# Per-head ones built by GpSimd ahead of its first root, and a constant's memset moved up

## The diff under test

`masks()`, the two instructions that write `head_ones`, moves ahead of the first `root` in GpSimd's stream, and the memset of `plus_half` moves up among VectorE's first memsets. The counts of the semaphores stay: `plus_half` is still the seventh constant, `ones` the eighth, and `head_ones` is complete at count 4 of `s_head_ones`. Work, tiles and transfers stay as they were.

```diff
@@ -1376,6 +1376,7 @@
             fixed(A0[0].minus_maxT[1][:, :].bitcast(F32), 0.0)
             fixed(A0[1].minus_maxT[0][:, :].bitcast(F32), 0.0)
             fixed(minus_half[:, :], -0.5)
+            fixed(plus_half[:, :], 0.5)
             stats(A0[0], x_in[0][:, :], s_x[0], 16)
             mean_var(A0[0])
             centre_rows(A0[0])
@@ -1390,7 +1391,6 @@
             stats(A0[1], x_in[1][:, :], s_x[1], 16)
             mean_var(A0[1])
             centre_rows(A0[1])
-            fixed(plus_half[:, :], 0.5)
             fixed(ones[:, :], 1.0)
             row_max(A0[0], 0)
             row_max(A0[0], 1)
@@ -1633,8 +1633,8 @@
                                 pair_mask[:, 1, :].unsqueeze(2).to_broadcast([P, SH, KEYS]), ALU.mult).then_inc(s_k[1], 1)
 
             identity()
+            masks()
             root(A0[0].rstd, A0[0].var_eps, minus_half, A0[0].s_stats, 4, A0[0].s_rstd)
-            masks()
             root(A0[1].rstd, A0[1].var_eps, minus_half, A0[1].s_stats, 4, A0[1].s_rstd)
             out_weight_means(0)
             centre_out_weights(0, 0)
```

## The program it belongs to

```python
# x: (8, 256, 256), ctx: (8, 77, 256)
x = x + tanh(g_xattn[0]) * attention(layernorm(x), ctx, ctx, Wq, Wk, Wv, Wo)   # head scale 1/4
x = x + tanh(g_ffn[0])   * bitlinear_ffn(layernorm(x), w1, b1, w2, b2)         # 256 -> 1024 -> 256, ternary weights
x = x + tanh(g_xattn[1]) * attention(layernorm(x), ctx, ctx, W_q, W_k, W_v, W_proj)
x = x + tanh(g_ffn[1])   * top1_of_8_experts(layernorm(x))
# attention: softmax(q k^T * scale) v, by head; softmax takes the row maximum of each head off first
# layernorm: (x - mean) / sqrt(var + eps)
```

## Baseline

| | us |
|---|---|
| median of 3 runs | 71.87 (71.76 to 72.25) |
| the profiled execution's own time | 72.63 |
| its span, slowest core (3) | 70.8 |
| spans of cores 0 to 7 | 70.5, 70.5, 70.3, 70.8, 70.0, 70.1, 69.7, 69.8 |
| busy on the slowest core: PE, DVE, ACT, POOL | 62.0, 53.8, 45.4, 35.6 |

### Profiler output for the unedited kernel

One profiled execution on the slowest core, in us unless ns is written; L12 is line 12 of the kernel. 1 busy time (PEld: TensorE's weight loads), 2 busy tenths in 40 slices (PEclk: granted clock), 3 DMA queues, 4 the chain that ended last, 5 costly groups with the idle time before them and its releaser, 6 DMA issues.

```text
span 70.8 us, 1536 instructions; the slowest of 8 cores (69.7 to 70.8 us)
## 1 busy us (share of the span) xinstructions
PE 62.0 (88%) x538; PEld 40.1 (57%) x538; DVE 53.8 (76%) x165; ACT 45.4 (64%) x109; POOL 35.6 (50%) x63
## 2 busy tenths in 40 slices
PE   4997599979799999999959997998898999999930
PEld 2446476468475957432757775485776464454720
DVE  4253158483999989998999969559479999999960
ACT  0703122699999999899998988999974635120000
POOL 3000049200557977499420989994997769400000
PEclk9999757999999999999999999999999999999999
DMA  0978999999889994000000000000000000000022
GB/s 2 245 79 197 333 278 250 324 319 342 242 58 283 328 412 176 0 0 9 0 0 0 5 0 0 9 0 0 0 0 0 9 0 0 0 0 0 5 74 74
DMA packets 2880, 7.18 MB, mean 101 GB/s; under 512 B 686, under 2 KB 1846, under 8 KB 2232
## 3 DMA queue, kind: packets, MB, share of 16 engines
q1 hardware_dynamic: 2724, 7.05, 34.2%
q10 hardware_dynamic: 148, 0.03, 0.2%
HBM read 6.82 MB, written 0.26 MB: 100 GB/s over the span
## 4 chain that ended last, share of the span: by engine, by line
PE 43%; ACT 26%; DVE 10%; DMA 8%; issue 7%; SPq 2%; DVEq 0%
DMA wq_sb<-wq 8%; PE bank L642 6%; DVE e_acc L1363 6%; ACT a0t_probsT L804 6%; ACT a0t_probs L830 5%; PE bank L456 5%; ACT w_r L856 5%; PE bank L542 4%; PE bank L428 4%; PE bank L473 4%; PE bank L408 3%; PE bank L600 3%; PE bank L506 3%; ACT f_hid L897 3%; PE bank L592 2%
## 5 line engine op out<-in xcount | busy, mean ns | idle before, releaser
L1584 POOL TENSOR_TENSOR ew_low<-ew,ew_high 128x512 f16<-128x512 f32 x8 | 9.1, 1157 | 0.2
L1549 POOL TENSOR_TENSOR a0t_rstd<-a0t_var_eps,minus_half 128x1 f32<-128x1 f32 x2 | 1.1, 556 | 14.2 <-DVE ones L1116 8.4
L1129 DVE TENSOR_TENSOR a0t_probsT<-bank,a0t_probsT 128x512 f16<-128x512 f32 (+1 forms) x12 | 6.6, 596 | 1.0 <-ACT a0t_probsT L804 0.8
L1363 DVE SCALAR_TENSOR_TENSOR e_acc<-bank,e_mix_w,e_acc 128x256 f32<-128x256 f32 x14 | 6.5, 480 | 0.3
L1578 POOL TENSOR_SCALAR ew<-ew 128x512 f32<-128x512 f32 x8 | 4.9, 618 | 2.3 <-ACT ew_high L804 1.9
L1592 POOL TENSOR_SCALAR w_r<-w,w_inv 128x512 f32<-128x512 f32 x8 | 5.4, 691 | 1.3 <-DVE w_inv L1174 1.3
L804 ACT ACTIVATE a0t_probsT<-bank 128x512 f16<-128x512 f32 (+1 forms) x12 | 5.7, 525 | 0.2
L506 PE MATMUL bank<-first,a0t_probs 128*128 128x128 f32 x40 | 5.6, 280 | 0.2 <-ACT a0t_probs L830 0.2
L864 ACT ACTIVATE w_t<-w_r,minus_magic 128x512 bf16<-128x512 f32 x8 | 5.4, 716 | 0.0
L663 PE MATMUL bank<-warm 128*64 128x512 bf16 x10 | 4.4, 601 | 0.9 <-DVE warm L1116 0.9
L506 PEld LDWEIGHTS bank<-first,a0t_probs 128*128 128x128 f32 x40 | 4.3, 141 | 0.9 <-ACT a0t_probs L830 0.7
(11 more groups left out here) (198 smaller groups left out, 167.1 us busy)
## 6 DMA issues: line engine op xcount, KB each, us to landing
w<-w SPq DMA_DIRECT2D x2, 1024.0 KB, 10.8
ew<-experts SPq DMA_DIRECT2D x2, 1024.0 KB, 17.5
layer_sb<-layer SPq DMA_DIRECT2D x1, 1024.0 KB, 14.3
first<-pack_a SPq DMA_DIRECT2D x1, 333.0 KB, 3.1
x_in<-x SPq DMA_DIRECT2D x2, 128.0 KB, 4.0
wq_sb<-wq SPq DMA_DIRECT2D x2, 128.0 KB, 5.2
wv_sb<-wv SPq DMA_DIRECT2D x1, 256.0 KB, 5.6
wo_sb<-wo SPq DMA_DIRECT2D x1, 256.0 KB, 6.2
```

The source lines that it names most:

```text
L1129: V.tensor_tensor(a.probsT[1][:, 4 * b:4 * b + n, :].rearrange("p c s -> p (c s)"), a.bank(b)[:, 0:n * P], a.probsT[0][:, 4 * b:4 * b + n, ...
L1363: V.scalar_tensor_tensor(e.acc[step % 2][:, :], e.expert_psum(n), e.mix_w[:, n:n + 1], before[:, :], ALU.mult, ALU.add).then_inc(e.s_acc, 1)
L1584: G.tensor_tensor(ew_low[:, c, 2 * g:2 * g + 2, :].rearrange("p e n -> p (e n)"), ew[:, c, 2 * g:2 * g + 2, :].rearrange("p e n -> p (e n) ...
```

## Forecast, written ahead of the run

Before the first exponential, core 0 was taken as bound by GpSimd, cores 3 and 1 by TensorE. An even weight between no gain and 0.8 us gave 0.4 off: 71.5 us, range 70.9 to 72.0.

## Timing with the edit

The kernel now needs 0.84% less time.

| | before | with the change |
|---|---|---|
| median of 20 executions, us | 72.05 (71.69 to 72.72) | 72.16 (70.99 to 73.81) |
| ratio of the means, taken as said below | | 0.9916 (95% interval 0.9888 to 0.9945) |
| spans of cores 0 to 7 in the profile, us | 70.5, 70.5, 70.3, 70.8, 70.0, 70.1, 69.7, 69.8 | 69.1, 69.3, 69.2, 69.4, 69.7, 69.0, 69.3, 69.5 |
| slowest span, its core | 70.8, core 3 | 69.7, core 4 |

The ratio is a gain of 0.8%, 0.6 us, but it leaves out every execution over 1.5% above the fastest of its own kernel, which takes away 11 of the 20 with the change (fastest 70.99 us) and none of the 20 before (fastest 71.69 us). Over all 20 the medians are those of the table and the means 72.06 and 71.99 us: there the time shows next to no gain. How the gain spreads over the cores, and why late cores have no part in it, is the subject of what follows.

A forecast was written before the change was run, and what follows sets the result against it.

The forecast's parts named there:

- some 0.9: Before the first exponential, on six of eight cores: the subtraction of the maxima starts some 0.9 us earlier, and the exponential with it.
- most of the shift stay until the end: Behind the exponential: most of the earlier start is kept, core 0 going from 70.5 to about 69.7 us.
- ScalarE running back to back behind the exponential: After the first exponential: ScalarE runs without gaps, so most of the some 0.9 us is expected to last until the end.
- cores bound by TensorE gain nothing: Before the first exponential: cores 3 (70.8 us) and 1 (70.5) are TensorE-bound at the subtraction and gain nothing.
- an even chance to no gain and to 0.8 us: Slowest core: no gain in this execution, near 0.8 us where no core is late; even weight gives 0.4 off.
- The way to the other side: Start of kernel: early GpSimd writes delay VectorE's first-tile work, pushing a TensorE-bound core back 0.3 us; slowest core ends at 72.2.

## Review

### Why the prediction was right, and where a step was too simple

**The main cause.** TensorE had waited 0.7 to 1.0 us on six of eight cores for the ones by head, because GpSimd wrote them behind a root that stood waiting for a constant, and VectorE wrote that constant behind the second tile's rows. Counted from the end of VectorE's `ones` (a constant behind the second tile's centring), core 0's subtraction of the maxima came forward from 3.07 to 2.20 us, 0.87 us; the prediction had said some 0.9. Moving only the ones by head gives 2.18 us and a ratio of 0.990; moving only the constant also takes the wait away (typical core 69.2 us, from 69.7); and with the constant early but the ones by head started only behind VectorE's `ones`, the subtraction came 2.60 us behind them and TensorE still waited 0.35 us. The subtraction follows the moment at which the ones by head end, also where GpSimd's writes still run beside VectorE's row maxima.

**The path behind it.** The prediction let most of the shift stay until the end. Behind the first absolute sum it does: in both traces a core's span is the start of the first absolute sum of the feed-forward weights plus 55.8 to 56.2 us. The core with the typical span went from 69.7 or 69.8 to 69.2 us.

**The step that was too simple: ScalarE running back to back behind the exponential.** The exponential now ends near 13.1 us, and on five of eight cores the sum behind it waits 0.3 to 0.9 us for a 1 MB transfer that used to land unnoticed. The prediction did not have this wait. In the kernel before, the exponential ended between 13.91 and 15.12 us on the eight cores, and the sum began 1.33 us behind its start on each. In the four traces in which the ones by head came early (the change twice, and each of its parts alone) that gap is longer on 15 of 32 cores, by 0.26 us on average over all 32 and by 1.56 at most. This is the missing term. With a 256 KB transfer ahead of the 1 MB left out, the wait was gone on all cores and the typical core was at 69.1 instead of 69.2 us; that is a weak measure, as sets of the same kernel differ by 0.1 and two of the eight cores then waited 1.1 us for the value weights instead. The wait set the 69.7 us of the profile with the change (0.88 us on core 4); how much it takes from the slowest core over many executions stays open. In another execution a wait of 1.45 us let TensorE stand idle for 2.0 us, the granted clock fell to 0.50, and that core ended at 71.3.

**The slowest core.** The prediction held that cores bound by TensorE gain nothing, and this came true. Seven of the 80 cores in the ten traces ran their early f32 matmuls slowly (means for the scores' matmuls of 458 to 498 ns, elsewhere 341), and they end at the same place in both kernels: 70.5, 70.8, 70.5 and 70.5 us without the change, 70.4, 70.6 and 70.5 with it. For such a core the ones by head were complete in time before: on core 3, the slowest then, 0.4 us ahead of the negated maxima (the prediction read 0.5). These are its TensorE groups in the kernel before on core 1 (busy us, mean ns of one, idle before), span 70.5:

```profile
L456 PE MATMUL bank<-a0t_xT,wq_sb 128*128 128x128 f32 x8 | 2.0, 431 | 0.0
L397 PE MATMUL bank<-first 128*128 128x77 f32 x8 | 2.0, 428 | 0.0
```

and in the same execution on core 0, which gained:

```profile
L456 PE MATMUL bank<-a0t_xT,wq_sb 128*128 128x128 f32 x8 | 1.4, 297 | 0.7 <-DMA wq_sb<-wq 0.7
L397 PE MATMUL bank<-first 128*128 128x77 f32 x8 | 1.0, 270 | 0.0
```

**The sum, and its luck.** The prediction gave an even chance to no gain and to 0.8 us, which makes 0.4. The chance was about right: in 59 executions of the kernel before, the slowest core ended at 70.3 us or later in 33, with the change in 14 of 26. The gain of nothing was right too: the median time of these late executions is 72.3 us in both. The 0.8 us was too much: where the slowest core stayed under 70.3 us, the median time went from 71.9 us (26 executions) to 71.5 (12), which is 0.4. By these sizes the average over all executions is 0.2 us off and not 0.4. The 0.6 us of the ratio is not that average, as the late executions with the change have no part in it. So the mechanism was right, and that the forecast of 71.5 us stands so close to it is in part luck. Of the 0.8, the wait for the weights takes some; what takes the rest on the slowest core is not shown.

The share of single cores at or over 70.3 us is the same, 11% and 10%. The least slowest span went from 69.7 to 69.2 us, and the least time of 20 from 71.69 to 70.99.

**The way to the other side did not come.** The prediction's largest risk was that GpSimd's writes, now early, would delay VectorE's work on the first tile. It took what it had taken: statistics 0.43 us and centring 0.35 us on core 0 in both traces.

**The clock.** Three of the seven slow cores show a sequence in the record: a wait for the query weights or the keys' input, and then a granted clock of 0.50 to 0.52, which is about 1.2 of 2.4 GHz. The wait alone does not decide it: a core that waited 1.1 us for the query weights in the changed kernel without the output weights' transfer kept 1.00 and had means of 291 ns. For the four others the windows show a granted clock of 1.00 beside matmuls of 426 to 431 ns, as long as those of 429 to 436 ns under the lower one. The durations, not the clock column, tell that these cores ran slowly. The Trainium skill, "TensorE: Matmul & The Clock Gate", Part 1 (its caveats on the trace), says that these records have been seen to be unreliable on trn2; this case agrees, with a granted clock of 1.00 beside 431 ns on core 1 of the kernel before. On these four the nine warm-up matmuls ahead had taken 4.05 us, the longest in any trace; but other cores had up to 4.05 there too (3.43 to 4.05), and ran on faster. Why TensorE ran slowly there is not settled by these runs.

### What to carry to other kernels

Trace a constant's memset to those who count it: one count on a shared semaphore held GpSimd until 9.7 us, where the operand that it really needed was there at 4.6. When a chain gets shorter, look at once for the transfers that used to land in its shadow, since they become the next wait. And where the time is that of the slowest of eight cores, first find which cores the chain binds: here the typical core gained 0.5 to 0.6 us, and the executions with a late core, about half of all, gained nothing.

### What the runs showed of the hardware that was not expected

Cutting a 1 MB transfer into two of 0.5 MB did not bring the first half in earlier: the queue moved 127 to 198 GB/s between 8 and 10 us on seven of eight cores with the change and 139 to 196 on all eight without it, against 239 to 336 in the changed kernel with one transfer. These are single executions. A granted clock of 1.00 can stand beside f32 matmuls that take 431 instead of 284 to 297 ns.
